# Attention by 512-query halves, with the values of one key tile in a block of eight instructions and one maximum for two score tiles

### What does this kernel compute?

```python
xn = _layernorm(x)                               # x: (4, 1024, 256)
attn = jnp.einsum('bhqd,bhkd->bhqk', query, key) / scale
attn = jax.nn.softmax(attn, axis=-1)
out = jnp.einsum('bhqk,bhkd->bhqd', attn, value)
out = out.transpose(0, 2, 1, 3).reshape(b, s, d_model)
x = x + (out @ Wo_w + Wo_b) + ffn(xn)
```

### Which lines change?

A group now goes through its queries in two halves of 512, one after the other, and in each half through the 8 key tiles. One key tile of one half is four score tiles (one for each head) and one block of values: four matmuls over 512 queries, which are eight instructions with float32's two records, into one PSUM bank that both halves share. ScalarE copies that bank out in the second iteration of the next half, between its second and third exponential, and the first block of values of that half waits for the copy. The exponentials go into a ring of four places of the same size in all. A maximum is taken over two banks at once, 1024 keys, and written negated, without the extra reduction that joined two halves; the side stream has two pairs of banks where it had three banks. One use of the side stream stands in front of every two score tiles. The norming, turning and output projection go by halves, at fixed slots, and in the last row the first half of the output leaves before the last group ends. In the expert stage the first group's maxima are paired in the same way.

```diff
-SLOTS = 3
-MAXES = 2 * G4 * QT
-AHEAD = 14
+PAIRS_KT = 1
+PAIRS_G = 2 * KT // PAIRS_KT
+PTILES = PAIRS_KT * G4
+HALF_P = PAIRS_G // 2
+SLOTS = 2 * G4 * KT // 2
+RING = 4 // PAIRS_KT
+BEFORE_TILE = (0, 2)
+MAXES = G4 * QT
+AHEAD = 7
 SCORES = (0, 1, 2)
-SIDE = (3, 7, 6)
+PVB = 3
+SIDE = (4, 6)
...
+    seq = [] if last and g == NG - 1 else [("max", n, 1) for n in range(AHEAD, MAXES)] + [("neg",)]
     if not (last and g >= NG - 2):
+        seq = seq[:-1] + [("max", 0, 2), ("max", 1, 2)] + seq[-1:] + [("max", n, 2) for n in range(2, AHEAD)]
+    extra = {}
+    if not (first and g == 0):
+        extra[6] = ("norm", 1)
+    extra[22] = ("norm", 0)
     if g == 0 and not first:
+        extra |= {2: ("turn", 0), 8: ("out", 0), 12: ("turn", 1), 17: ("out", 1)}
+    if last and g == NG - 1:
+        extra |= {25: ("turn", 0), 29: ("out", 0)}
+    out = []
+    pace = max(1.0, len(seq) / SLOTS)
     at = 0
+    for slot in range(SLOTS):
+        upto = min(len(seq), int(pace * (slot + 1) + 1e-6))
+        out.append(([extra[slot]] if slot in extra else []) + seq[at:upto])
+        at = upto
...
-            def outputs(n, half):
...
+            def outputs(number, half):
+                act.wait_ge(s["pv_ready"], (number + 1) * HALF_P)
+                nc.scalar.activation(pvs[:, half, :], PS[:, PVB, :], ACT.Copy).then_inc(s["pv_done"], 1)
             def attend_row(b, first, last):
                 for g in range(NG):
                     n = b * NG + g
-                    if first and g == 1:
...
+                    for p in range(PAIRS_G):
+                        if not (first and g == 0 and p < RING):
+                            act.wait_ge(s["pv_ready"], n * PAIRS_G + p - RING + 1)
+                        for i in range(PTILES):
+                            tile = p * PTILES + i
+                            act.wait_ge(s["sc_ready"], n * TILES + tile + 1)
+                            nc.scalar.activation(expP[:, p % RING * PAIRS_KT + i // G4, i % G4, :], PS[:, score_bank(g, tile), :],
                                                  ACT.Exp, scale=SCALE).then_inc(s["exp_done"], 1)
-                        if not (first and g == 0) and st in (2, 4):
-                            outputs(n, st // 2 - 1)
+                            if p % HALF_P == 1 and i == 1 and not (first and g == 0 and p == 1):
+                                if first and g == 0:
+                                    for c in range(2):
+                                        act.wait_ge(s[f"o_out{c}"], 64 * E // 2)
+                                outputs(2 * n + p // HALF_P - 1, (p // HALF_P + 1) % 2)
             attend_row(0, True, False)
...
-            def negate_maxima(which, count):
-                dve.wait_ge(s["side_done"], count)
-                nc.vector.tensor_reduce(nmax, hmax[:, which, :].rearrange("p (t k) -> p t k", k=2), AX.X, ALU.max, negate=True).then_inc(s["nmax_done"], 1)
+            def max_into(which, n, bank):
+                return nc.vector.tensor_reduce(nmax[:, which, n], PS[:, bank:bank + 2, :].rearrange("p b k -> p (b k)"),
+                                               AX.X, ALU.max, negate=True)
...
                     if u[0] == "max":
-                        which = (g + u[2]) % 2
-                        nc.vector.tensor_reduce(hmax[:, which, u[1]:u[1] + 1], PS[:, bank, :], AX.X, ALU.max).then_inc(s["side_done"], 1)
-                        if u == ("max", 0, 2):
-                            negate_maxima(1 - which, count + k)
-                        elif u[1] == MAXES - 1 and seq[k + 1] == ("neg",):
-                            negate_maxima(which, count + k + 1)
+                        max_into((g + u[2]) % 2, slice(u[1], u[1] + 1), bank).then_inc(s["side_done"], 1)
...
-            def side_use(u, count, bank, g, n):
-                pe.wait_ge(s["side_done"], count - (1 if g is None else 2))
-                if g is None:
-                    g = NG - 1
+            def side_use(u, count, bank, g, n, done):
+                pe.wait_ge(s["side_done"], done)
                 if u[0] == "max":
                     q, k = (qkb[(g + u[2]) % NG][0:KROWS, o, :, :] for o in range(2))
-                    j, rest = divmod(u[1], 2 * QT)
-                    qt, half = divmod(rest, 2)
-                    ins = mm(PS[:, bank, :], q[:, j, qt * P:(qt + 1) * P], k[:, j, half * 512:(half + 1) * 512], start=True, stop=True)
+                    j, qt = divmod(u[1], QT)
+                    for half in range(2):
+                        ins = mm(PS[:, bank + half, :], q[:, j, qt * P:(qt + 1) * P], k[:, j, half * 512:(half + 1) * 512], start=True, stop=True)
...
-            def values(g, n, kt, quarter, first):
...
+            def values(g, n, p, first):
+                pe.wait_ge(s["exp_done"], n * TILES + (p + 1) * PTILES)
+                if p == 0:
+                    pe.wait_ge(s["vg_done"], n + 1)
+                if p % HALF_P == 0 and not (first and p == 0):
+                    pe.wait_ge(s["pv_done"], 2 * n + p // HALF_P)
+                for i in range(PTILES):
+                    kt, j = p % HALF_P * PAIRS_KT + i // G4, i % G4
+                    ins = mm(PS[LO * j:LO * j + VW, PVB, :], Vg[:, g % 2, kt, j, :], expP[:, p % RING * PAIRS_KT + i // G4, j, :],
+                             start=kt == 0, stop=kt == KT - 1)
+                ins.then_inc(s["pv_ready"], 1)
             def attend_row(b, first, last):
                 for g in range(NG):
                     n = b * NG + g
                     k = before_group(g, first, last)
+                    stream = side_stream(g, first, last)
+                    flat = [None] + flat_stream(g, first, last)
+                    at = 0
                     pe.wait_ge(s["aug_in"], n * 48 + 48)
                     if not (last and g >= NG - 2):
                         pe.wait_ge(s[f"qk_in{(g + 2) % NG}"], (b + (g + 2) // NG) * 288 + 288)
-                    for st, places in enumerate(side_stream(g, first, last)):
...
+                    for p in range(PAIRS_G):
+                        for i in range(PTILES):
+                            tile = p * PTILES + i
+                            number = n * TILES + tile
+                            kt, j, half = p % HALF_P * PAIRS_KT + i // G4, i % G4, p // HALF_P
+                            for slot in [p * len(BEFORE_TILE) + m for m, at_tile in enumerate(BEFORE_TILE) if at_tile == i]:
+                                for u in stream[slot]:
+                                    if first and k == 0:
+                                        pe.wait_ge(s["o_done"], E + 1)
+                                    use = side_base(b) + k
+                                    source = {"neg": ("max", MAXES - 1, 1), "turn": ("norm", u[-1]), "out": ("turn", u[-1])}.get(u[0])
+                                    side_use(u, use, side_bank(first, k), g, n, use if flat[at] == source else use - 1)
+                                    k += 1
+                                    at += 1
+                            if g == 0 and tile == 0:
+                                if not first:
+                                    pe.wait_ge(s["exp_done"], number)
+                            elif not (first and g == 0 and tile < 3):
+                                pe.wait_ge(s["exp_done"], number - 2)
+                            mm(PS[:, score_bank(g, tile), :], qkb[g][0:AUG, 1, j, kt * P:(kt + 1) * P],
+                               qkb[g][0:AUG, 0, j, half * 512:(half + 1) * 512], start=True, stop=True).then_inc(s["sc_ready"], 1)
+                        if p > 0:
+                            values(g, n, p - 1, first and g == 0)
+                        elif not (first and g == 0):
+                            values((g - 1) % NG, n - 1, PAIRS_G - 1, False)
...
-            for quarter in range(4):
-                values(NG - 1, B * NG - 1, KT - 1, quarter, False)
+            values(NG - 1, B * NG - 1, PAIRS_G - 1, False)
             for k, u in enumerate(tail_uses):
-                if k in tail_needs:
-                    pe.wait_ge(s["side_done"], TAIL + tail_needs[k])
-                side_use(u, TAIL + k, side_bank(True, TAIL - LEAD + k), 0, B * NG)
+                side_use(u, TAIL + k, SIDE[k % 2], 0, B * NG, TAIL + k)
```

More of the change, by code:

```diff
@@ L33 @@
 KT = S // P
-HALVES = 2 * G4 * KT
+TILES = 2 * G4 * KT
 QT = S // P
@@ L82, in end @@
         return self.base + n
-SLOTS = 3
-MAXES = 2 * G4 * QT
-AHEAD = 14
+PAIRS_KT = 1
[7 more added lines that the diff above has]
+AHEAD = 7
 SCORES = (0, 1, 2)
-SIDE = (3, 7, 6)
+PVB = 3
+SIDE = (4, 6)
 def side_stream(g, first, last):
-    steps = G4 * KT
-    more = [] if last and g == NG - 1 else [("max", n, 1) for n in range(AHEAD, MAXES)]
-    late = [("neg",)] if more else []
+    seq = [] if last and g == NG - 1 else [("max", n, 1) for n in range(AHEAD, MAXES)] + [("neg",)]
     if not (last and g >= NG - 2):
```

(167 more changed lines are left out.)

31 lines of the change are left out of this document (6 added, 25 removed).

### What does the profiler show before the change?

One profiled execution on the slowest core, in us unless ns is written; L12 is line 12 of the kernel. 1 busy time (PEld: TensorE's weight loads), 2 busy tenths in 40 slices (PEclk: granted clock), 3 DMA queues, 4 the chain that ended last, 5 costly groups with the idle time before them and its releaser, 6 DMA issues.

```text
span 1318.7 us, 23738 instructions
## 1 busy us (share of the span) xinstructions
PE 1248.4 (95%) x8022; PEld 522.7 (40%) x8022; DVE 928.1 (70%) x1805; ACT 691.9 (52%) x1221; POOL 285.3 (22%) x211
## 2 busy tenths in 40 slices
PE   4799968999999999999999999999999999999998
PEld 1244445666666652323323433323243332342324
DVE  7698983332222268888898788887979889879812
ACT  3523321311111127776776667775657677656795
POOL 6658866534333220000001000001000000100010
PEclk9899977999999999999999999998999999999999
DMA  8713344666533210311313304203022022100010
GB/s 255 234 37 108 99 96 129 201 163 150 139 91 90 52 19 10 49 32 19 50 28 55 50 2 81 50 3 83 16 35 72 12 49 57 26 2 2 33 34 33
DMA packets 78068, 90.57 MB, mean 69 GB/s; under 512 B 14344, under 2 KB 62472, under 8 KB 77832
## 3 DMA queue, kind: packets, MB, share of 16 engines
q1 hardware_dynamic: 71816, 80.63, 25.0%
q0 software_dynamic: 6144, 8.52, 3.4%
HBM read 59.11 MB, written 29.49 MB: 67 GB/s over the span
## 4 chain that ended last, share of the span: by engine, by line
PE 75%; DVE 9%; issue 6%; POOL 6%; DMA 2%; ACT 1%; DVEq 0%; SPq 0%; POOLq 0%; ACTq 0%
PE PS L1293 21%; PE PS L1200 19%; PE PS L1318 16%; PE PS L1266 8%; POOL acc L600 3%; PE PS L1217 2%; PE PS L1249 2%; DVE qkbuf L852 1%; DMA arena<-table,idx 1%; DVE qkbuf L849 1%; PE PS L1208 1%; POOL arena L560 1%; PE PS L1177 1%; PE PS L1112 1%; DVE stat L761 1%
## 5 line engine op out<-in xcount | busy, mean ns | idle before, releaser
L730 ACT ACTIVATE expP<-PS 128x512 f32<-128x512 f32 x1024 | 555.4, 595 | 262.4 <-PE PS L1318 261.9
L960 DVE TENSOR_REDUCE marks<-PS 128x1 f32<-128x512 f32 x960 | 626.2, 688 | 75.1 <-PE PS L1200 73.9
L1293 PE MATMUL PS<-expP,Vg 128*17 128x256 f32 x4096 | 321.2, 386 | 0.1
L1200 PE MATMUL PS<-arena 96*128 96x512 bf16 x512 | 190.8, 384 | 0.0
L1200 PE MATMUL PS<-qkbuf 96*128 96x512 bf16 x448 | 169.2, 386 | 5.2 <-issue 2.9
L1318 PE MATMUL PS<-qkbuf 99*128 99x512 bf16 x512 | 153.8, 381 | 0.0
L1318 PE MATMUL PS<-arena 99*128 99x512 bf16 x512 | 153.4, 380 | 0.0
L1293 PEld LDWEIGHTS PS<-expP,Vg 128*17 128x17 f32 x4096 | 68.2, 95 | 209.5 <-issue 204.7
L698 ACT ACTIVATE arena<-PS,arena 128x512 f32<-128x512 f32 x64 | 43.9, 687 | 194.5 <-PE PS L1249 194.5
L551 POOL COPY Vg<-V 128x544 f32 (+1 forms) x16 | 10.8, 713 | 521.1 <-PE PS L1293 521.1
L1249 PE MATMUL PS<-arena,expP 128*128 128x512 f32 x256 | 119.2, 592 | 1.9 <-DVE arena L994 1.7
(11 more groups left out here) (137 smaller groups left out, 1013.9 us busy)
## 6 DMA issues: line engine op xcount, KB each, us to landing
expP<-fc SPq DMA_DIRECT2D x16, 1024.0 KB, 7.6
qk<-arena SPq DMA_DIRECT2D x96, 128.0 KB, 2.3
qkbuf<-qk SPq DMA_DIRECT2D x112, 64.0 KB
arena<-qk SPq DMA_DIRECT2D x112, 64.0 KB
qkbuf<-x SPq DMA_DIRECT2D x8, 512.0 KB, 4.8
acc<-arena SPq DMA_DIRECT2D x8, 512.0 KB, 3.6
table<-arena SPq DMA_DIRECT2D x8, 512.0 KB, 4.0
arena<-acc SPq DMA_DIRECT2D x4, 1024.0 KB, 9.9
```

Of the source, the lines that this page charges most:

```text
L730: nc.scalar.activation(expP[:, kt % 2, j, half * 512:(half + 1) * 512], PS[:, score_bank(g, st, half), :], ACT.Exp, scale=SCALE).then_inc( ...
L960: nc.vector.tensor_reduce(hmax[:, which, u[1]:u[1] + 1], PS[:, bank, :], AX.X, ALU.max).then_inc(s["side_done"], 1)
L1200: ins = mm(PS[:, bank, :], q[:, j, qt * P:(qt + 1) * P], k[:, j, half * 512:(half + 1) * 512], start=True, stop=True)
L1293: ins = mm(PS[LO * j:LO * j + VW, 4 + half, q0:q0 + 256], Vg[:, g % 2, kt, j, :], expP[:, kt % 2, j, quarter * 256:(quarter + 1) * 256], s ...
```

### How long did it take before?

| | before |
|---|---|
| time, median of 3 runs | 1321.34 us (1321.24 to 1322.84) |
| profiled execution, its own time | 1320.56 us |
| its span | 1318.7 us |
| TensorE busy (matmul) | 1248.4 us, 95% |
| VectorE busy | 928.1 us, 70% |
| ScalarE busy | 691.9 us, 52% |
| GpSimd busy | 285.3 us, 22% |
| share of the chain that ended last: TensorE | 75% |

### Did it help?

The kernel now needs 1.7% more time.

| | before | after |
|---|---|---|
| time, median of 4 runs | 1321.29 us | 1344.34 us (1338.77 to 1345.88) |
| ratio, 95% interval | 1 | 1.0169 [1.0136, 1.0203] |
| span of the profiled execution | 1318.7 us | 1342.7 us |
| TensorE busy | 1248.4 us, 95% | 1210.0 us, 90% |
| VectorE busy | 928.1 us | 859.8 us |

The change made the kernel slower by 23 us, while TensorE and VectorE have less to do. The time went into waits.

The account below looks back on a forecast made before the run. TensorE was taken as the bound in attention. Block of values -50, shared bank +24, extra uses +6, shorter tail -5 sum to -25 us, so about 1296 us, 1272 to 1318 in 8 cases of 10.

Parts of the forecast that it names:

- Block of eight: In attention, two blocks of values made one: a half's key tile costs 2.85 us instead of 3.06, 50 us less.
- Maximum over two banks: On VectorE in attention, a maximum over 1024 should cost about 1.23 us, two of them 2.45 in 2.85.
- The shared bank: In attention, TensorE's values wait some 0.8 us for ScalarE's copy-out, twice in a group: 24 us more.
- Extra uses: Extra uses between two pairs of banks in attention may cost 0.4 us per group, 6 us more.
- The end: The last group follows ScalarE and gains little; a shorter tail returns some 5 us.
- 16 x 0.21: In attention groups with maxima, 16 blocks of values each, with 0.21 us less per key tile of a half.
- The way to the other side that was named: Maxima's bf16 parts late, TensorE waits 2 us; shared bank 1.5 us per half: 1347 us; slower given 0.11.

### Why was the prediction wrong?

It said 1296 us, and the kernel took 1344.

**The main cause of the slowdown is two waits, one that the forecast left out and one that it had.** The output projection of a finished row now stands in the first group of the next row, at slot 8 of the side stream's 32, where it stood in the second group before, and the rows that it is added to are not there: their load is issued only behind the next row's loads and took 16.7 and 14.5 us at the first and third row change, the bias another 4.5, and VectorE, which has to do that sum before the next maximum, holds TensorE for 10.1 and 8.5 us at these two of three row changes, with a granted clock of 0.50 behind. With the load issued two groups earlier, and nothing else, the kernel took 1320.6 us instead of 1344.3. With ScalarE's copy of the shared bank put ahead of the exponentials, and nothing else, it took 1317.9. With both it took 1301.0, 1.6% less than the kernel before. Either of the two waits alone is as large as the whole slowdown; together they are worth 43 us and not 24 + 26, as each covers some 7 us of the other.

**Block of eight: right.** The forecast had 2.85 us for a key tile of a half instead of 3.06. The trace after shows 2.87 in the first and last row and 2.82 in the others.

**Maximum over two banks: right in its length.** 1.22 us were measured for 1.23. That VectorE therefore has room in a tile of 2.85 us was true of the tiles with two uses only.

**The shared bank: right.** The forecast had a wait of 0.8 us twice in a group, 24 us; its own two times, 643.05 and 643.76, give 0.71. Block to block the wait cost 0.8 us in the first and last row and 0.66 in the others, and without it the kernel was 26 us faster, or 19.5 with the early load already in.

**The failed step: no term for where the output projection went.** The sum had "extra uses between two pairs of banks" for everything that moved in the side stream, one price of 0.4 us per group and nothing for what they wait for. The term that was left out, the wait for the rows of the output's sum, cost 24 us, or 17 with the copy already ahead.

**Extra uses: mis-sized.** The forecast had 0.4 us per group, 6 us in all. In a group inside a row, the kernel before spends 50.0 us on 32 steps of 1.53, so 1.0 on its extra uses. After the change two normings of finished values cost 0.54 each, and the turning of the maxima, a use more than there are slots, cost 1.38, in all 2.5, and so 1.4 us more, about 20 us over 14 groups. With 16 tiles of 2.88 and two copies of 0.74 that makes 50.0 us a group in the first row, as before; with tiles of 2.82 it was 49.0 in the second and third. It isn't a matter of the slot: with both waits gone, the turning moved next to another maximum left the kernel at 1301.8 us, against 1301.0 without that move. Where a slot holds a use more, the chain of waits goes from TensorE to VectorE's maxima of 1.22 us; that a third pair of banks would take this away was not tried.

**The end: lost time where the forecast had some back.** The forecast had 5 us back from a shorter tail. The tail behind the last exponential is 2.7 us shorter (16.8 before, 14.1 after), but the last two groups and the end together became 9.6 us longer, of which 2.8 go when the copy is put ahead. In the last group ScalarE sets the pace, and with the order by whole key tiles it runs out of scores: before, thirty exponentials follow one another without a gap (first line); after, there is a gap behind every four.

```profile
1272.02 16.32 ACT L730 ACTIVATE expP<-PS 128x512 f32<-128x512 f32 x30
```

```profile
1297.51 2.06 ACT L713 ACTIVATE expP<-PS 128x512 f32<-128x512 f32 x4 [0.38 <-PE PS L1297]
...
1299.95 2.07 ACT L713 ACTIVATE expP<-PS 128x512 f32<-128x512 f32 x4 [0.38 <-PE PS L1297]
```

The start of one four to that of the next is 2.44 us; before, two steps of that group took 2 x 1.09. The three score banks are used up while TensorE does a block of values of 0.98 us. Over 16 tiles that is some 4 us, an estimate. And the first half's output, which left the tail, now stands as a block of 3.6 us in that group. These parts are read from the two traces, no run took them apart.

**Partly in the forecast, and to the good:** GpSimd's first copy of values that follows a finished group comes 4.9 us earlier. Some 3.0 of that the sum had, as 16 x 0.21 less 0.4 for that group; the rest it had not.

Put together: the two waits took 43 us where the sum had 24 for one, so +19; about +14 for the extra uses (1.0 a group more than forecast); about +15 for the last two groups and the end without the copies (+6.8 where the sum had 3.0 back for one group and 5 for the tail); and -2 for the start. That is 46 of the 48 us between forecast and measurement. The first of these was measured by taking the waits out; the others are read from the traces.

**The way to the other side that was named** (three bf16 parts that arrive late, and 1.5 us for a copy) did not come about: a copy cost 0.8 at most, and no wait for those parts shows at the start of a group.

### What carries over to other kernels?

When work moves to an earlier place in a fixed order, list what it waits for, with the time at which each of these is there in the trace before, and not only how long it takes. A sum that waits for a slow side input holds up all that stands behind it in its engine's program, here VectorE's maxima for 13.2 us, and through two full pairs of banks TensorE for 10.1; moving the load earlier took that away, and no other stretch of the kernel grew by it. An average of free time on an engine (two maxima of VectorE, 2.45 us in a tile of 2.85) says nothing about a slot with one use more: count the buffers that let the other engine run ahead of it.

### What did the runs show of the hardware?

Behind a wait of 10.1 us TensorE ran at a granted clock of 0.50, 1.2 GHz of 2.4, for some 6 us, in which a block of values took 1.91 us instead of 1.05. By an estimate from these rows, 6 us at half clock for 3 at full, that makes the wait about 3 us dearer than its own row says. At the turn of the row loop both kernels have stretches at half clock too, after gaps of 2.9 us before and of 2.4 and 1.4 us after.

One and the same load of 1 MB took 16.7, 9.3 and 14.5 us from its issue to its use at the three row changes, and 14.3, 9.5 and 10.4 in the kernel before; what makes the difference was not taken apart.
